# Edge residual add moved from VectorE to GpSimd, gathers without an index bound, and a square root taken from the sums of squares

**Profile.** One profiled execution on the slowest core, in us unless ns is written; L12 is line 12 of the kernel. 1 busy time (PEld: TensorE's weight loads), 2 busy tenths in 40 slices (PEclk: granted clock), 3 DMA queues, 4 the chain that ended last, 5 costly groups with the idle time before them and its releaser, 6 DMA issues. The chain is left out here.

```text
span 1007.1 us, 15054 instructions
## 1 busy us (share of the span) xinstructions
PE 832.4 (83%) x3848; PEld 526.4 (52%) x3848; DVE 886.7 (88%) x1820; ACT 789.3 (78%) x1629; POOL 709.0 (70%) x611
## 2 busy tenths in 40 slices
PE   1167899889989989989979989989889899898970
PEld 1034555655655655555555565555565465565650
DVE  4759899989989989999899899899899899898871
ACT  1178789889889879888878878978978978888950
POOL 5777057787877877777777787777787777773214
PEclk9989999999999999999999999999999999999996
DMA  4243334344253253253253434344425325335110
GB/s 130 75 135 129 112 112 149 105 139 156 83 169 128 82 181 117 94 170 118 89 176 117 142 122 125 121 137 141 157 83 171 126 87 181 119 83 171 59 46 35
DMA packets 46143, 122.65 MB, mean 122 GB/s; under 512 B 14866, under 2 KB 17880, under 8 KB 39694
## 3 DMA queue, kind: packets, MB, share of 16 engines
q1 hardware_dynamic: 27022, 103.87, 29.8%
q0 software_dynamic: 19072, 18.33, 7.5%
HBM read 83.02 MB, written 40.37 MB: 123 GB/s over the span
## 5 line engine op out<-in xcount | busy, mean ns | idle before, releaser
L425 POOL DMA_INDIRECT XG<-in_x,GIDX x400 | 484.4, 1211 | 166.5 <-issue 118.5
L1109 PE MATMUL GATE<-HT,DW 128*128 128x512 f32 x800 | 380.4, 608 | 43.5 <-DVE U L582 28.8
L431 POOL DMA_INDIRECT out<-RES,FIRST_SIDX x196 | 220.6, 1125 | 113.0 <-issue 58.8
L920 ACT ACTIVATE XN<-X,SHIFT,RSTD 128x64 f32<-128x64 f32 x800 | 275.2, 431 | 0.6
L1109 PEld LDWEIGHTS GATE<-HT,DW 128*128 128x128 f32 x800 | 142.4, 192 | 209.7 <-issue 150.1
L1145 PE MATMUL EP<-ROWP,MST 128*128 128x128 f32 x392 | 85.0, 302 | 32.0 <-DVE MX L618 31.6
L920 ACT ACTIVATE NN<-U,DB 128x512 f32<-128x512 f32 x100 | 71.9, 719 | 39.0 <-DVE U L582 39.0
L1164 PE MATMUL EP<-SW,HOT 128*128 128x256 f32 x392 | 100.6, 379 | 0.0
L529 DVE BATCH_NORM_STATS2 STATS<-X 128x6 f32<-128x128 f32 x400 | 85.7, 284 | 10.9 <-DMA X<-in_x 9.4
L1145 PEld LDWEIGHTS EP<-ROWP,MST 128*128 128x128 f32 x392 | 66.5, 213 | 37.0 <-issue 37.0
L1100 PE MATMUL TIN<-ID,XN 128*128 128x128 f32 x400 | 64.3, 284 | 23.6 <-ACT XN L920 23.5
(11 more groups left out here) (170 smaller groups left out, 1380.9 us busy)
## 6 DMA issues: line engine op xcount, KB each, us to landing
SEG<-seg_rows SPq DMA_DIRECT2D x25, 1536.0 KB
X<-in_x SPq DMA_DIRECT2D x25, 1024.0 KB, 7.5
out<-OUT SPq DMA_DIRECT2D x25, 1024.0 KB, 5.1
XG<-in_x,GIDX POOLq DMA_INDIRECT x400
parked<-RES SPq DMA_DIRECT2D x25, 256.0 KB
out<-RES,FIRST_SIDX POOLq DMA_INDIRECT x196
ATT<-attr_rows SPq DMA_DIRECT2D x75, 30.0 KB
attr_rows<-X SPq DMA_DIRECT2D x1, 750.0 KB
```

Of the source, the lines that this page charges most:

```text
L425: pool.indirect_dma_start(XG[b.slot][:, t, w, :], None, x, bass.IndirectOffsetOnAxis(GIDX[:, at:at + 1], 0), bounds_check=bound, oob_is_er ...
L431: pool.indirect_dma_start(out, bass.IndirectOffsetOnAxis(index[:, at + t:at + t + 1], 0), results[:, t, :], None, bounds_check=bound, oob_ ...
L920: return act.activation(out_, in_, func, **kw)
L1109: mm(GATE[:, g, :], DW[:, g, :], HT[c % 2][:, :], start=True, stop=True).then_inc(q["gates_done"], 1)
```

**Old kernel.**

| | before |
|---|---|
| median of 3 runs | 1010.22 us (1008.71 to 1012.56) |
| the profiled execution: time, span | 1008.81 us, 1007.1 us |
| VectorE (DVE) busy | 886.7 us (88%) |
| TensorE (PE) busy | 832.4 us (83%) |
| ScalarE (ACT) busy | 789.3 us (78%) |
| GpSimd (POOL) busy | 709.0 us (70%) in 611 instructions |
| mean granted TensorE clock | 0.973 of full speed |

**Reference program.**

```python
h = jnp.maximum(_layernorm(x), 0.0)              # per row: (x - mean) / sqrt(var + 1e-5)
# gnn(h): over nodes 0..99999, edges (src, dst)
m = h @ weight[0]
msg = concat([m[dst] * ew, m[src] * ew, (attr[:, :3] @ W_e + b_e) * ew]) @ W_pre + b_pre
agg = [mean, min, max, std] of msg by dst        # rows without an edge: 0, 0, 0, sqrt(1e-5)
out = concat([m, agg, agg * amp, agg * amp * att]) @ W_post + b_post
gi, gh = out @ W_ih.T + b_ih, h @ W_hh.T + b_hh  # a GRU cell: gates r, z, n
gnn = (1 - z) * n + z * h
x = x + gnn                                      # the residual add
```

**Change tried.** Three things change.

1. The residual add of the edges, `RES = DG + XG`, leaves VectorE. GpSimd does it at the start of its step, ahead of the gathers. VectorE signals `mix_done` after the sum before it, and GpSimd signals `res_done`. VectorE's last sum into `DG` now waits until GpSimd has read `DG` of the block before.
2. The gathers have no `bounds_check`. The scatters keep theirs.
3. ScalarE takes the square root of `SSQ / C + EPS` itself, by its scale and bias, straight from the statistics. VectorE's multiply-add that made `VAR` goes. Also, `keep_old(i, 1)` goes ahead of `post_scaled(p)`.

```diff
-PER_STEP = 20
+PER_STEP = 14
...
-        VAR = sb("VAR", [P, GROUPS + 2 * TILES])
+        SD = sb("SD", [P, GROUPS + 2 * TILES])
+        EPSC = sb("EPSC", [P, 1])
...
# GpSimd
                         pool.indirect_dma_start(XG[b.slot][:, t, w, :], None, x,
-                                                bass.IndirectOffsetOnAxis(GIDX[:, at:at + 1], 0),
-                                                bounds_check=bound, oob_is_err=False).then_inc(gathered[b.slot], 16)
+                                                bass.IndirectOffsetOnAxis(GIDX[:, at:at + 1], 0)).then_inc(gathered[b.slot], 16)
+
+            def finish(b, tiles=TILES):
+
+                t = slice(0, tiles)
+                pool.wait_ge(q["mix_done"], b.times(1, 1))
+                if b.off > 1:
+                    pool.wait_ge(scattered[b.par], b.next(-2).pair(16 * TILES))
+                    pool.wait_ge(q["parked_rows"], b.times(16, -16))
+                pool.tensor_tensor(RES[b.par][:, t, :], DG[:, t, :], XG[b.slot][:, t, 0, :], ALU.add)\
+                    .then_inc(q["res_done"], 1)
...
                 ends, more = i.off >= 2, i.off + 2 < BLOCKS
+                if ends:
+                    finish(i.next(-2))
                 if more:
                     gather(i.next(2), 0)
...
+            finish(before_last)
             scatter(before_last, final=True)
+            finish(last, LAST_TILES)
             scatter(last, final=True, tiles=LAST_TILES)
...
# VectorE
-                making("stats_e", last)
+                last.then_inc(q["edge_stats_done"], 1)
...
-                making(f"stats{c}", last)
-
-            def variance(b):
-                after("stats_e", *(f"stats{c}" for c in range(CHUNKS)))
-                ts(VAR[:, :].rearrange("p (k w) -> p k w", w=2), SSQ, 1.0 / C, EPS, ALU.mult, ALU.add).then_inc(q["var_ready"], 1)
+                last.then_inc(q["row_stats_done"], 1)
...
-                making("rstd", dve.reciprocal(RSTD[:, :], VAR[:, :]))
+                making("rstd", dve.reciprocal(RSTD[:, :], SD[:, :]))
...
             def edge_mix_plus(b, tiles=TILES):
                 t = slice(0, tiles)
+                wait(dve, q["res_done"], b.times(1))
                 after("dg")
-                making("dg", tt(DG[:, t, :], DG[:, t, :], NG[:, t, :], ALU.add))
-
-            def edge_residual(b, tiles=TILES):
-                t = slice(0, tiles)
-                if b.j is not None or b.off > 1:
-                    dve.wait_ge(scattered[b.par], b.next(-2).pair(16 * TILES))
-                    dve.wait_ge(q["parked_rows"], b.times(16, -16))
-                after("dg")
-                tt(RES[b.par][:, t, :], DG[:, t, :], XG[b.slot][:, t, 0, :], ALU.add).then_inc(q["res_done"], 1)
+                tt(DG[:, t, :], DG[:, t, :], NG[:, t, :], ALU.add).then_inc(q["mix_done"], 1)
...
                 input_n(i, 1)
+                keep_old(i, 1)
                 if old:
                     post_scaled(p)
-                keep_old(i, 1)
...
-                    variance(n)
...
-                    edge_residual(p)
...
# ScalarE
-                    act.wait_ge(q["var_ready"], b.times(1, 1))
-                    act_on(VAR[:, :], VAR[:, :], ACT.Sqrt).then_inc(q["sd_ready"], 1)
+                    act.wait_ge(q["edge_stats_done"], b.times(1, 1))
+                    act.wait_ge(q["row_stats_done"], b.times(CHUNKS, CHUNKS))
+                    act_on(SD[:, :].rearrange("p (k w) -> p k w", w=2), SSQ, ACT.Sqrt, scale=1.0 / C, bias=EPSC[:, 0:1])\
+                        .then_inc(q["sd_ready"], 1)
```

More of the change, by code:

```diff
@@ L262, in gnn_kernel @@
             td_done td_copied gates_done sig_r sig_z t_u tanh_d y_ready to_done out_done
-            var_ready sd_ready
+            edge_stats_done row_stats_done sd_ready
             shift_ready xn_scaled norm_done h_kept parked_rows
             vt_done vt_copied qk_done qk_evac scan_done means_ready squares_ready v_ready std_ready
-            o_done od_done t3_done t3_copied g_done sig_g gru_u tanh_g res_done
+            o_done od_done t3_done t3_copied g_done sig_g gru_u tanh_g mix_done res_done
             gathered0 gathered1 gathered2 gathered3 scattered0 scattered1
@@ L405, in _ @@
             pool.memset(CARRY[:, :], 0.0)
+            pool.memset(EPSC[:, :], EPS)
             pool.memset(ONE[:, :], 1.0).then_inc(q["zeroed"], 1)
@@ L514, in edge_stats @@
                                         XG[b.slot][:, t, :, :].rearrange("p w c -> p c w"))
-                making("stats_e", last)
+                last.then_inc(q["edge_stats_done"], 1)
             def centre_edges(b):
-                after("stats_e")
+                dve.wait_ge(q["edge_stats_done"], b.times(1, 1))
                 wait(dve, q["h_kept"], b.times(1))
@@ L851, in _ @@
             dve.sem_inc(q["flags_made"], 1)
-            variance(b0)
             rstd(b0)
@@ L914, in _ @@
             edge_mix_plus(last, LAST_TILES)
-            edge_residual(last, LAST_TILES)
         @block.scalar
```

**Forecast.** GpSimd and VectorE were taken to share the bound: 35.8 us and 36.0 us a step after the change, 36.3 us with alternation. That is 0.5 us less over 22 steps, 11 us, giving 1000 us, range 986 to 1026 us.

**Effect.** New time over old: 0.9743, so faster.

| | before | after |
|---|---|---|
| median | 1010.52 us | 984.72 us |
| span of the profiled execution | 1007.1 us | 982.6 us |
| VectorE busy | 886.7 us | 868.3 us |
| GpSimd busy | 709.0 us | 669.5 us |
| ScalarE busy | 789.3 us | 791.0 us |

The ratio is 0.9743, with a 95% interval of 0.9719 to 0.9767: 26 us less. One execution of the changed kernel took 1728.5 us, where the other three took 984.3 to 985.0 us; it is left out, and no trace explains it.

What follows compares the result with a forecast made beforehand.

Steps and rivals of the forecast that it cites:

- The bound's term: GpSimd's gathers without a bound: assumed to save 0.1 us each, 1.6 us a step, with no row showing it.
- VectorE's 36.0 us: VectorE's forecast need per step after the change, beside 35.8 us for GpSimd and 36.8 us a step before.
- VectorE's 0.8 us of saved work: The 0.68 us add and 0.37 us multiply-add leaving VectorE, counted as about 0.8 us a step because neighbouring instructions overlap.
- The 0.3 us for alternation: Some alternation between GpSimd and VectorE, lifting the expected step from VectorE's 36.0 us to 36.3 us.
- The cost of the add on GpSimd: Two-input 128x512 residual add in GpSimd's step: 1.3 us with the semaphore hop, from a 0.52 us memset at least doubled.
- the prediction's strongest other way: Bound costs nothing, or GpSimd's add takes 1.5 us or more: steps grow 0.6 to 0.8 us, about 1026 us; slower: 0.34.
- the short hop: Root taken straight from the sums shortens a hop by 0.4 us, held to be already in VectorE's 0.8 us.

**Why the prediction was wrong.**

The direction and the view of two engines that share the bound were right; the size was not. The forecast was 1000 us, 11 us less than before, in a range from 986 to 1026 us; measured were 984.7 us, 26 us less.

**Main cause: the index bound on the gathers.** With the bound taken from the gathers alone the kernel took 996.3 us, 14 of the 26 us less. With everything changed but the bound kept it took 1029.4 us, 19 us more than before. So without this part the other two make the kernel slower, and with it they add 11.6 us of gain. The mechanism is GpSimd's queue of 24 indirect transfers a step: a gather took 1211 ns before and takes 1036 ns now, 16 of them a step. Before, VectorE waited 16.0 us for gathered rows in 13 steps; without the bound 1.5 us, once. With the bound kept and the add on GpSimd it waited 50.1 us, and in 7 of 11 steps the add started with no idle time before it, as GpSimd's queue came last.

**The bound's term was too small.** No row of before showed what a bound costs, and 0.1 us a gather was assumed, 1.6 us a step. Taking it away alone cut a gather from 1211 to 1065 ns, 0.146 us, or 2.3 us a step. Putting it back into the changed kernel raised one from 1036 to 1192 ns, 0.156 us. The shortest gathers went from 0.99 to 0.94 us only; the rest is in the longer ones, of which there are also fewer. Between 130 and 960 us 161 of 336 gathers took over 0.08 us more than the shortest before, and 107 with the bound taken away alone. By itself this term would not have moved the forecast: it put GpSimd at 35.8 us a step, and the sum went by VectorE's 36.0 us.

**VectorE's pace was reckoned from the wrong number.** This is the step of the prediction that failed. The forecast took VectorE's 0.8 us of saved work from the whole step of 36.8 us and got 36.0 us. But those 36.8 us held 0.7 us in which VectorE waited for gathered rows (16.0 us over some 23 steps). Its own pace was 36.8 - 0.7 = 36.1 us, and the kernel with the gathers alone changed ran at 36.15 us. From there the same 0.8 us leads to 35.3 us; measured were 35.54 us. The wait and the work had both to be taken off, since the shorter queue removes the one and the moved instructions the other.

**The 0.3 us for alternation was not there.** Before, both engines alone needed 36.1 to 36.2 us a step: GpSimd, too, waited for VectorE in five of the ten steps, 0.6 us a step beyond its usual gaps. The step was 36.8 us since they held each other up in turn, and the forecast had this in its 36.0 us already. In the changed kernel GpSimd waits for VectorE in every step, for 1.19 us or more. Nothing is left to alternate, and the step is 35.54 us.

**The cost of the add on GpSimd was about right.** 1.3 us with the hop was forecast; 1.27 us and 0.27 us until the next gather were measured, and the 0.27 us stand in place of the usual gap of 0.30 us. Its price is real: with the bound kept the step grew from 36.81 to 37.44 us, 0.63 us, where the prediction's strongest other way said 0.6 us or more a step and about 1026 us, against 1029.4 us measured. That agreement is partly luck: GpSimd needed only about 36.6 us of the 37.44 us, and waited for VectorE in the rest. That way needed the bound to cost nothing, and it does not.

**The work taken from VectorE gave less than its length, and the root more.** The forecast put 0.8 us a step on both, mostly the add. Measured, the step fell from 36.15 to 35.54 us, 0.6 us. The add, 0.68 us long, gave 4 us when it left VectorE with `VAR` still made there: VectorE then waited 8.6 us for ScalarE's `H` and 5.1 us for TensorE's `TOUT`. With the root taken from the sums, moving the add gave 2 us, which the intervals do not resolve. The root from the sums gave 9 us on VectorE's old work, and 8 us with the add moved. Here the prediction dismissed the short hop as already counted. ScalarE waited 0.8 us in each step for `VAR`, and waits 0.4 us for the last row statistics now. With the same multiply-add run idly on VectorE, the kernel took 987.7 us, against 992.4 us when ScalarE waited for it. So 4.7 us belong to ScalarE's wait, less some part of the 1.3 us, not resolved, that the order of `keep_old` measured. The path is in the traces: ScalarE's root is followed by a table load of 1.28 us and by `RZ`, and VectorE's next edge product starts 0.03 us after `RZ` ends in each of the ten steps with `VAR`. VectorE lost some 0.2 us a step there, and with the root earlier and the idle instruction in place it lost nothing. The 3 us left fit the instruction's own time on VectorE, which is not resolved. That ScalarE's root itself grew from 243 to 360 ns did not outweigh this.

The Trainium skill, "Perfetto Trace Analysis", section "Identifying the Most-Contended Engine", says to find the bottleneck of VectorE, ScalarE and GpSimd by occupancy and to optimise the highest first. The trace differs here: GpSimd had the lowest busy share, 70%, and the shorter gathers on it gave more than half of the gain. The 0.30 us before each of its 24 transfers is not counted as busy, 7.2 us of a step of 36.8 us. The measurement decides.

What stays open: what sets the 35.54 us of the changed kernel. In each of its ten steps VectorE's product again starts 0.02 to 0.03 us after ScalarE's `RZ` ends, so ScalarE's root, table load and `RZ` still hold VectorE there; what it would gain without them is not shown, as no run changed ScalarE's or TensorE's own work. Why the longer gathers shrank by more than the shortest ones was not tried either.

**What to carry to other kernels.**

Where two engines share a bound, take each one's own pace first: the step less that engine's waits for the other. Then subtract what each saves, and take the larger of the two; savings and removed waits add up. If both wait for each other, the step is longer than either one's pace; here it was 36.8 us against 36.1 to 36.2 us. Put a queue of software-made transfers down with its gaps, not with its busy share, and where gathered indices are known to be in range, try them without a bound before moving work onto that queue. A hop between engines that the in-order stream of a third engine waits on is worth its own term, even if the instruction is short.

**What the runs showed of the hardware that was not expected.**

A bound on a gather of 128 rows of 256 bytes cost 0.15 us of 1.2 us in GpSimd's issue: 1211 against 1065 ns in one pair of kernels, 1192 against 1036 ns in the other. Of that, 0.05 us is in the shortest gathers (0.99 and 0.94 us), and the rest comes from those that take longer and from their number.

ScalarE's square root over 128x48 took 243 ns from a plain tile without scale and bias, and 360 ns from the strided statistics with scale and a bias tile. The runs do not separate the three.
